# Attention scores on TensorE: both mask products first, then products that alternate between the lower and the upper 64 rows

## The chip, the cores and the metric

The kernel runs on one core of a Trainium2 chip. The metric is the device time of one execution in microseconds; the kernel before has a median of 1713.04 us over three runs (1706.88 to 1721.42). Below, a "half" is half of the 16 heads of one tile of tokens.

## What is computed

64 images of 37 tokens (36 patches and a class token) and 256 features pass through a patch embedding, an attention layer, a mixture of experts with the best expert per token, a Mamba-2 block and a second mixture with the two best experts. Only the attention layer is touched by the change. Cut to it, the reference is:

```python
q = (x @ Wq).reshape(N, S, 16, 64).transpose(0, 2, 1, 3)      # k and v likewise
logits = jnp.einsum('nhid,nhjd->nhij', q, k) * scale + causal
attn = jax.nn.softmax(logits, axis=-1)
out = jnp.einsum('nhij,nhjd->nhid', attn, v)
out = out.transpose(0, 2, 1, 3).reshape(N, S, 1024) @ Wo + bo
h = h + out
```

## The kernel before, in words

Three images make a tile of TT = 111 tokens, and there are NT = 22 tiles. Each stage of the program (embedding, attention, first experts, Mamba, second experts) is a block with a barrier behind it, so what attention gains or loses shifts all that follows.

In the attention block each engine runs its own list of steps for every tile, in a software pipeline that `run` writes out: a pair `(lag, step)` means that in turn t the step works on tile t - lag. The steps stand in the order in which the engine issues them, and semaphores tie the engines together. TensorE's list for a turn is: `values(0)` (tile t-2), `output` (t-4), `turn(0)` (t-3), `values(1)` (t-2), `turn(1)` (t-3), **`scores(0)`** (t-2), `turn(2)`, `mix(0)`, `turn(3)` (all t-3), **`scores(1)`** (t-2), `mix(1)` (t-3), and in every second turn `queries_keys` for two tiles. Turns without `queries_keys` are called short here, turns with it long.

The names that matter:

- `qk` holds queries and keys, transposed: a chunk of 128 partitions is two heads, one in partitions 0 to 63 (p = 0) and one in partitions 64 to 127 (p = 1). A score product of one head (line 577) therefore contracts over 64 partitions, with 111 columns of weights and 111 of moving data, all in float32. The profile has two records for each of these products.
- `psS[0:TT, hf, p, 0:4*TT]` receives the scores: half hf has two PSUM buffers of 512 floats for each partition, one for p = 0 and one for p = 1, with four heads side by side in each. A mask product (line 571: the identity times `mask`, bf16, 444 columns) fills a buffer first, and the four score products add to it.
- VectorE's `shift(hf)` takes the row maximum from `psS` into `top` (line 684) and writes the shifted scores to `s` (line 688). ScalarE takes the exponential (line 666); VectorE divides by the sum (lines 698 to 702).
- `turn(q)` transposes four heads of the probabilities into `psT` (line 588); ScalarE's `keep_pT` copies them to `pT` (line 648). `psT` is a single buffer, so each `turn` waits for the copy of the one before.
- `mix(hf)` multiplies with the values into `psO` (line 604): 111 partitions are contracted, and the two heads of a pair go to the lower and the upper 64 output partitions, one after the other. ScalarE keeps the rounded part as `oTh` (line 657) and VectorE's `rest(hf)` the remainder as `oTl` (line 711). `mix(1)` waits for `rest(0)`; `output` (line 536, into `psO`) waits for `rest(1)`.
- VectorE's list for a turn is: `add`, `shift(0)`, `rest(0)`, `shift(1)`, `rest(1)`, `scale(0)`, `scale(1)`, statistics.

Of the kernel before, what the change touches and what calls it, by code (L numbers as in the profile page):

```python
# [68 lines left out]
def reused(eng, sem, i, depth, per=1, extra=0):  # L69

    if isinstance(i, int) and i < depth:
        return
    eng.wait_ge(sem, (i - depth + 1) * per + extra)
# [377 lines left out]
def attention(g, weights, split):  # L451
# [4 lines left out]
    with ExitStack() as c:  # L456
# [44 lines left out]
        def qk_unit(t, n):  # L501
            return n if isinstance(t, int) and t == 0 else t * 6 - 2 + n
# [18 lines left out]
        def _(pe):  # L521
# [44 lines left out]
            def scores(hf):  # L566
                def fn(i, k):
                    pe.wait_ge(proj_freed, qk_unit(i if k % 2 == 0 else i - 1, 7) + 1)
                    reused(pe, shifted, i, 1, 2, hf - 1)
                    for p in range(2):  # L570
                        nc.tensor.matmul(psS[0:TT, hf, p, 0:4 * TT], identb[0:TT, 0:TT], mask[0:TT, :],
                                         start=True, stop=False)
                        for j in range(4):
                            ch = hf * 4 + j
                            q = qk[64 * p:64 * p + 64, (k // 2) % 2, ch, (k % 2) * TT:(k % 2 + 1) * TT]
                            kk = qk[64 * p:64 * p + 64, (k // 2) % 2, KI + ch, (k % 2) * TT:(k % 2 + 1) * TT]
                            mm = nc.tensor.matmul(psS[0:TT, hf, p, j * TT:(j + 1) * TT], q, kk,  # L577
                                                  start=False, stop=j == 3)
                    mm.then_inc(scores_done, 1)
                return fn  # L580
# [1401 lines left out]
```

## Time and profile before

| | before |
|---|---|
| median of 3 runs | 1713.04 us |
| lowest to highest | 1706.88 to 1721.42 us |
| span of the profiled execution | 1710.1 us |
| TensorE (PE) busy in it | 1412.1 us, 83% |
| weight loads (PEld) | 1259.9 us, 74% |
| VectorE (DVE) busy | 1008.6 us, 59% |
| ScalarE (ACT) busy | 848.9 us, 50% |

The profile comes from one execution. PE stands for matmuls and PEld for the loads of their stationary operand. The page cuts the span into 40 equal slices; PEclk is TensorE's granted clock in tenths of full speed (9 is 0.9 or more). A row of the windows gives the stretch, its length, then busy time with the number of instructions for PE, PEld, DVE, ACT and POOL, then the mean granted clock, the DMA share and GB/s; a window of one line's instructions has PE and PEld alone. A wait is: who waited, for whom, us in total, times, longest. A row of the timeline gives the start, the time from the first start to the last end of a merged group, the engine, the line and the instruction, the partitions x columns, how many records are merged and, in brackets, the idle time ahead of it and what ended it. Matmuls overlap in such rows, so the distance from one row's start to the next row's start is the time that a group takes up on the engine.

### The profile page before, as it was taken

The numbers are of one execution on the slowest core, as the hardware profiler recorded it, in microseconds if no ns is written. First come the engines' busy times: TensorE is split into PE (matmuls) and PEld (weight loads), VectorE is DVE, ScalarE is ACT, GpSimd is POOL, SyncE is SP. The second block draws the span as 40 slices with busy tenths as digits, with TensorE's granted clock in tenths as the row PEclk, the third lists the DMA queues.
The fourth block names the chain that finished last, engine by engine and source line by source line (L and its number), as shares of the span: only waits on it lengthen the run. The fifth ranks groups of instructions, "written<-read, shape, count | busy, mean of one in ns | idle before, by whom it ended". The sixth has DMA issues, their size and how long they took to land. (4 is left out here: it accounts for less than half of the span.)

```text
span 1710.1 us, 32615 instructions
## 1 busy us (share of the span) xinstructions
PE 1412.1 (83%) x10510; PEld 1259.9 (74%) x10510; DVE 1008.6 (59%) x1804; ACT 848.9 (50%) x1776; POOL 430.3 (25%) x516
## 2 busy tenths in 40 slices
PE   7789999999996638999557898889864499999991
PEld 5678888888885538899556776667654499999991
DVE  3525555555555635454556789999756455545555
ACT  0233434343442116767356766666422277777780
POOL 1310000000001412222213465555430122222223
PEclk9899999999997559999858999999987699999995
DMA  7300000000001236666300000000000444454426
GB/s 237 86 1 2 1 1 1 1 0 0 0 0 45 81 124 239 211 220 212 83 1 1 1 1 1 0 0 0 1 29 31 170 155 153 134 173 155 146 55 177
DMA packets 63059, 125.24 MB, mean 73 GB/s; under 512 B 19197, under 2 KB 46106, under 8 KB 55049
## 3 DMA queue, kind: packets, MB, share of 16 engines
q1 hardware_dynamic: 51376, 100.76, 18.3%
q0 software_dynamic: 6720, 18.36, 3.4%
q10 hardware_dynamic: 4888, 5.20, 0.9%
q8 instruction: 39, 0.64, 0.1%
q14 instruction: 36, 0.29, 0.1%
HBM read 189.47 MB, written 16.60 MB: 121 GB/s over the span
## 5 line engine op out<-in xcount | busy, mean ns | idle before, releaser
L1800 PE MATMUL ffn_ps<-ffn_xbT,ffn_w 128*128 128x128 f32 x2240 | 276.0, 284 | 23.3 <-DMA ffn_bias<-in_b 23.2
L1800 PEld LDWEIGHTS ffn_ps<-ffn_xbT,ffn_w 128*128 128x128 f32 x2240 | 268.9, 200 | 26.6 <-issue 26.5
L1866 DVE TENSOR_TENSOR ffn_hid_low<-ffn_hid,ffn_hid_high 128x1024 fp32r<-128x1024 f32 x70 | 85.8, 1225 | 236.0 <-ACT ffn_hid_high L1842 236.0
L1836 ACT ACTIVATE ffn_hid<-ffn_ps,ffn_bias 128x128 f32<-128x128 f32 x560 | 159.2, 369 | 123.4 <-PE ffn_ps L1800 123.3
L1871 DVE TENSOR_TENSOR ffn_w_low<-ffn_w,ffn_w_high 128x2048 fp32r<-128x2048 f32 x70 | 160.4, 2292 | 39.8 <-ACT ffn_w_high L1848 39.8
L1813 PE MATMUL ffn_ps<-ffn_w_high,ffn_hid_high 128*128 128x256 f32 x560 | 166.4, 297 | 13.4 <-issue 6.7
L1709 POOL DMA_INDIRECT ffn_y_rows<-ffn_yb,ffn_target x70 | 69.1, 987 | 375.5 <-DVE ffn_yb L1860 375.5
L1813 PE MATMUL ffn_ps<-ffn_w_high,ffn_hid_low 128*128 128x256 f32 x560 | 160.4, 286 | 0.0
L1813 PE MATMUL ffn_ps<-ffn_w_low,ffn_hid_high 128*128 128x256 f32 x560 | 160.3, 286 | 0.0
L1396 DVE SCALAR_TENSOR_TENSOR m_acc<-m_raw,conv_w,m_acc 128x111 f32<-128x111 f32 x396 | 148.7, 443 | 12.2 <-ACT m_acc L1325 10.6
L1848 ACT ACTIVATE ffn_w_high<-ffn_w 128x2048 fp32r<-128x2048 f32 x70 | 133.0, 1900 | 1.8 <-DMA ffn_w<-in_W 1.8
L1813 PEld LDWEIGHTS ffn_ps<-ffn_w_high,ffn_hid_high 128*128 128x128 f32 x560 | 108.9, 194 | 18.2 <-issue 17.6
L684 DVE TENSOR_REDUCE top<-psS 111x8 f32<-111x888 f32 x44 | 47.6, 1082 | 121.7 <-PE psS L577 121.7
L1813 PEld LDWEIGHTS ffn_ps<-ffn_w_low,ffn_hid_high 128*128 128x128 f32 x560 | 109.3, 195 | 0.0
L1813 PEld LDWEIGHTS ffn_ps<-ffn_w_high,ffn_hid_low 128*128 128x128 f32 x560 | 109.2, 195 | 0.0
L1700 POOL DMA_INDIRECT ffn_xb<-ffn_x_rows,ffn_source x70 | 68.1, 973 | 142.5 <-POOLq L96 103.3
L648 ACT ACTIVATE pT<-psT 111x444 f32<-111x444 f32 x88 | 47.4, 539 | 109.6 <-PE psT L588 109.2
L1226 PE MATMUL psC<-m_xs,wx 128*128 128x111 f32 x528 | 82.8, 323 | 18.6 <-DVE after_r L1378 12.5
L1226 PEld LDWEIGHTS psC<-m_xs,wx 128*128 128x128 f32 x528 | 78.6, 235 | 21.9 <-issue 14.3
L513 POOL CAST xh<-xT 128x444 fp32r (+1 forms) x11 | 6.1, 552 | 342.0 <-PE psP L536 339.9
L577 PE MATMUL psS<-qk 64*111 64x111 f32 x704 | 90.4, 269 | 0.0
L577 PEld LDWEIGHTS psS<-qk 64*111 64x111 f32 x704 | 74.9, 173 | 19.4 <-issue 19.4
(253 smaller groups left out, 3409.0 us busy)
## 6 DMA issues: line engine op xcount, KB each, us to landing
ffn_w<-in_W SPq DMA_DIRECT2D x140, 1024.0 KB
ffn_bias<-in_b SPq DMA_DIRECT2D x70, 128.0 KB
patches<-in_patchesT SPq DMA_DIRECT2D x22, 333.0 KB
ffn_yg<-ffn_y_rows SPq DMA_DIRECT2D x21, 288.0 KB, 5.0
ffn_x_rows<-xr SPq DMA_DIRECT2D x22, 111.0 KB
ffn_x_rows<-ln_xn SPq DMA_DIRECT2D x22, 111.0 KB
out<-h SPq DMA_DIRECT2D x7, 288.0 KB
ffn_xb<-ffn_x_rows,ffn_source POOLq DMA_INDIRECT x70, 3.7
```

The source lines that it names most:

```text
L577: mm = nc.tensor.matmul(psS[0:TT, hf, p, j * TT:(j + 1) * TT], q, kk, start=False, stop=j == 3)
L684: nc.vector.tensor_reduce(tv.rearrange("q (p j) -> q p j", p=2), src, AX.X, ALU.max)\
L1226: mm = nc.tensor.matmul(psC[:, u % 2, half * TT:(half + 1) * TT], wx[:, kc, ch * 128:(ch + 1) * 128], xs[:, k, kc, :], start=kc == 0, stop ...
L1396: ins = nc.vector.scalar_tensor_tensor(out=dst, in0=src, scalar=conv_w[:, ch, tap:tap + 1], in1=dst, op0=ALU.mult, op1=ALU.add)
L1700: pool.indirect_dma_start(xb[:, b % 2, j, :], None, self.x_rows, bass.IndirectOffsetOnAxis(ap=self.source[:, at:at + 1], axis=0))\
L1709: pool.indirect_dma_start(self.y_rows, bass.IndirectOffsetOnAxis(ap=self.target[:, at:at + 1], axis=0), yb[:, d % 2, j, :], None).then_inc ...
L1800: mm = nc.tensor.matmul(ps1[:, (s * NU + u) % 4, q * BLOCK:(q + 1) * BLOCK], w1[:, s, kc, f * 128:(f + 1) * 128], xbT[:, s, kc, :], start= ...
L1813: mm = nc.tensor.matmul(ps2[:, (s * SUB + j) % 2, 0:D], x[:, s, f, j * 128:(j + 1) * 128], w[:, s, f, :], start=f + m == 0, stop=f == KF - ...
L1836: ins = nc.scalar.activation(hid[:, f, :], ps1[:, (s * NU + u) % 4, q * BLOCK:(q + 1) * BLOCK], ACT.Silu, bias=bias1[:, s, f:f + 1])
L1848: nc.scalar.activation(w2h[:, s, :, :], w2[:, s, :, :], ACT.Copy).then_inc(w2_high, 1)
L1866: nc.vector.tensor_tensor(hidl[:, k % 2, :, :], hid[:, :, :], hidh[:, k % 2, :, :].bitcast(F32), ALU.subtract).then_inc(hid_low, 1)
L1871: nc.vector.tensor_tensor(w2l[:, k % 2, :, :], w2[:, k % 2, :, :], w2h[:, k % 2, :, :].bitcast(F32), ALU.subtract).then_inc(w2_low, 1)
```

## The change

The two mask products of a half are issued together, ahead of all score products. The eight score products then run over j outside and p inside, so that each one uses the other half of the array's rows than its neighbour, and the other PSUM buffer. The last product is the same as before (j = 3, p = 1), and the single signal `scores_done` stays on it. No instruction is added or removed, and no wait is changed.

```diff
                     for p in range(2):
                         nc.tensor.matmul(psS[0:TT, hf, p, 0:4 * TT], identb[0:TT, 0:TT], mask[0:TT, :],
                                          start=True, stop=False)
-                        for j in range(4):
-                            ch = hf * 4 + j
+                    for j in range(4):
+                        ch = hf * 4 + j
+                        for p in range(2):
                             q = qk[64 * p:64 * p + 64, (k // 2) % 2, ch, (k % 2) * TT:(k % 2 + 1) * TT]
                             kk = qk[64 * p:64 * p + 64, (k // 2) % 2, KI + ch, (k % 2) * TT:(k % 2 + 1) * TT]
                             mm = nc.tensor.matmul(psS[0:TT, hf, p, j * TT:(j + 1) * TT], q, kk,
```

TensorE's order in one turn of the steady part, before: from `turn(1)` over `scores(0)`, `turn(2)`, `mix(0)`, `turn(3)`, `scores(1)` to `mix(1)` (psT is the transposes' buffer, psO that of `mix`, psS that of the scores; the sizes are weight columns x moving columns or partitions x columns as the listing has them).

```order
260 L588 MATMUL psT<-ident,s 111x111 x4
261 L571 MATMUL psS<-mask,identb 111x444
262 L577 MATMUL psS<-qk 111x111 x4
263 L571 MATMUL psS<-mask,identb 111x444
264 L577 MATMUL psS<-qk 111x111 x4
265 L588 MATMUL psT<-ident,s 111x111 x4
266 L604 MATMUL psO<-pT,v 64x111 x8
267 L588 MATMUL psT<-ident,s 111x111 x4
268 L571 MATMUL psS<-mask,identb 111x444
269 L577 MATMUL psS<-qk 111x111 x4
270 L571 MATMUL psS<-mask,identb 111x444
271 L577 MATMUL psS<-qk 111x111 x4
```

The same place of the changed kernel (its line numbers from 578 on are one higher):

```order
256 L589 MATMUL psT<-ident,s 111x111 x4
257 L571 MATMUL psS<-mask,identb 111x444 x2
258 L578 MATMUL psS<-qk 111x111 x8
259 L589 MATMUL psT<-ident,s 111x111 x4
260 L605 MATMUL psO<-pT,v 64x111 x8
261 L589 MATMUL psT<-ident,s 111x111 x4
262 L571 MATMUL psS<-mask,identb 111x444 x2
263 L578 MATMUL psS<-qk 111x111 x8
```

In each half the mask product of p = 1 has moved ahead of four score products, and the two runs of four have become one run of eight that alternates. What stands around them is in the same order as before. The other engines' instructions and order are the same.

## Rows read from the trace of the kernel before

**Rows 1.** The page: TensorE's clock in 40 slices of 42.75 us.
```profile
PEclk9899999999997559999858999999987699999995
```

**Rows 2.** Windows: the attention stage, and the stage behind it.
```profile
107.00:548.00 441.00, 431.58 (x3595) 374.37 (x3593) 242.69 (x329) 174.24 (x300) 14.46 (x18) 0.98 0.00 1
548.00:720.00 172.00, 109.11 (x801) 105.05 (x802) 87.93 (x209) 68.83 (x146) 48.16 (x71) 0.73 0.47 162
```

**Rows 3.** Waits from 107 to 548: us in total, times, longest.
```profile
PE psO L536 <- DVE oTl L711: 6.7, 13, 1.9
DVE top L684 <- PE psS L577: 121.7, 44, 19.0
```

**Rows 4.** The same window, PE and PEld of line 577 alone, then of line 571.
```profile
107.00:548.00 441.00, 90.42 (x704) 74.90 (x704) 0.98 0.00 1
107.00:548.00 441.00, 32.94 (x88) 11.44 (x88) 0.98 0.00 1
```

**Rows 5.** Timeline of PE, from `turn(1)` to `turn(3)` of one turn.
```profile
408.11 0.55 PE L588 MATMUL psT<-ident,s 111*111 111x111 f32 x4
408.50 0.35 PE L571 MATMUL psS<-mask,identb 111*111 111x444 bf16 x1
408.78 1.03 PE L577 MATMUL psS<-qk 64*111 64x111 f32 x8
409.74 0.40 PE L571 MATMUL psS<-mask,identb 111*111 111x444 bf16 x1
410.06 1.03 PE L577 MATMUL psS<-qk 64*111 64x111 f32 x8
411.02 0.64 PE L588 MATMUL psT<-ident,s 111*111 111x111 f32 x4
411.59 0.99 PE L604 MATMUL psO<-pT,v 111*64 111x111 f32 x16
412.51 0.64 PE L588 MATMUL psT<-ident,s 111*111 111x111 f32 x4
```

**Rows 6.** Timeline of PE: two products with 512 columns, one behind the other.
```profile
402.36 0.39 PE L536 MATMUL psP<-Wv_low,xh 128*111 128x512 f32 x1
402.59 0.39 PE L536 MATMUL psP<-Wv_high,xl 128*111 128x512 f32 x1
```

**Rows 7.** Timeline of PEld: loads of eight score records, and the first of `mix(0)`.
```profile
408.78 0.85 PEld L577 LDWEIGHTS psS<-qk 64*111 64x111 f32 x8 [0.24 <-issue]
...
411.59 0.20 PEld L604 LDWEIGHTS psO<-pT,v 111*64 111x64 f32 x4
```

**Rows 8.** Timeline of DVE: `shift(0)`, `rest(0)`, start of `shift(1)`, end of the turn.
```profile
411.22 1.08 DVE L684 TENSOR_REDUCE top<-psS 111x8 f32<-111x888 f32 x1 [4.20 <-PE psS L577]
412.43 1.08 DVE L688 TENSOR_TENSOR s<-psS,top 111x888 f32<-111x888 f32 x1
413.43 0.61 DVE L711 TENSOR_TENSOR oTl<-psO,oTh 128x444 fp32r<-128x444 f32 x1
415.61 1.08 DVE L684 TENSOR_REDUCE top<-psS 111x8 f32<-111x888 f32 x1 [1.58 <-PE psS L577]
...
423.72 0.42 DVE L719 TENSOR_TENSOR h<-h,psO 111x256 f32 x1
```

**Rows 9.** Timeline of ACT: the copies of `psT`, and that of `psO`.
```profile
408.80 0.53 ACT L648 ACTIVATE pT<-psT 111x444 f32<-111x444 f32 x1
...
412.62 0.54 ACT L657 ACTIVATE oTh<-psO 128x444 fp32r<-128x444 f32 x1 [0.39 <-PE psO L604]
413.18 0.54 ACT L648 ACTIVATE pT<-psT 111x444 f32<-111x444 f32 x1
```

**Rows 10.** Timeline of PE: `mix(1)`, and the first product of `output`.
```profile
415.50 0.99 PE L604 MATMUL psO<-pT,v 111*64 111x111 f32 x16
...
418.39 0.37 PE L536 MATMUL psO<-Wo_high,oTh 128*111 128x256 f32 x1 [0.32 <-DVE oTl L711]
```

**Rows 11.** Window of one short turn, from `turn(0)` to the next `turn(0)`.
```profile
406.33:421.30 14.97, 14.65 (x122) 11.92 (x121) 8.69 (x11) 5.93 (x10) 1.52 (x2) 1.00 0.00 0
```

## The prediction

> **What bounds the kernel now.** I read the page first. TensorE is the busiest engine (83% of the span), and its clock shows a 9 in every slice of the attention stage but the last, a 7 that also holds what comes behind (slices 3 to 13) [rows 1]. The windows show that stage, 107 to 548 us: of 441.0 us TensorE has matmuls in flight for 431.6 (98%), at a mean granted clock of 0.98, so nearly all of it at the full level of 2.4 GHz; VectorE works 242.7 us (55%) and ScalarE 174.2 us (40%) [rows 2]. The table of waits agrees: TensorE's largest wait for anybody is 6.7 us (13 times, `output` for the remainder `oTl`), while VectorE waits 121.7 us for scores, all 44 times [rows 3]. So this stage is as long as TensorE's list, and the barrier behind it hands on what TensorE saves.
>
> What to see in the timeline [rows 5] is how long each group holds the engine, from its start to the start of the next.
>
> - Four transposes hold it 0.39 us (408.11 to 408.50) when the same array shape stands before and behind them: 0.097 us for each. Two steps on, the same four between score products and `mix` hold it 0.57 us (411.02 to 411.59). The difference, **0.18 us, is the price of one change of shape**. It has two parts. The group's own extent grows from 0.55 to 0.64 us: 0.09 for a weight load that nothing covers. The other 0.09 us is a gap at the end, before the next group's first load.
> - Eight records of score products (four products) hold it 0.96 us (408.78 to 409.74). That is 0.09 us of uncovered load, eight records at 0.097 us (0.78) and 0.09 us of gap behind them.
> - Sixteen records of `mix` hold it 0.92 us (411.59 to 412.51): **twice the records in the same time**. Its neighbours go to different halves of the array's columns, and the records run two at a time, in eight slots of 0.097 us, plus 0.05 for a shorter first load and 0.09 of gap.
>
> A half of the scores thus costs 411.02 - 408.50 = 2.52 us: mask 0.28, scores 0.96, mask 0.32, scores 0.96. There are 44 (88 mask records, two for each half; 704 score records, sixteen for each half) [rows 4], so 110.9 us, a quarter of the stage.
>
> **The change, part by part.**
>
> *Both masks first.* Between shapes the old order changes four times in each half (mask to scores, scores to mask, mask to scores, scores to transposes), the new one twice. One change into scores (0.18 us) goes, and one into a mask (0.09 of gap and about 0.05 of load, since its row holds 0.32 against 0.28 for the first mask, which has no uncovered load). Now the second mask follows the first. No row shows two 444-column masks in a row; the nearest is a pair with 512 columns, 0.23 us apart [rows 6], and 0.23 x 444/512 = 0.20. Bounds: not under 0.28 - 0.09 = 0.19, the mask's own streaming, and not over 0.32, what it holds today. The last mask keeps its 0.28. Masks: 0.60 becomes 0.48.
>
> *Alternating halves.* The trace of before has no neighbours on different row halves. The upper bound is 16 records one at a time: 0.09 + 16 x 0.097 + 0.09 = 1.73 us. The lower bound is today's `mix`, 0.92 us. I take two at a time with today's longer first load: 0.09 + 8 x 0.097 + 0.09 = 0.96 us, because `mix` is the nearest row in every way: float32, 111 moving columns, two records for a product, neighbours on separate parts of the array. Its weight loads are quick enough for that: four lie within 0.20 us [rows 7], though they have 64 columns where a score product has 111. The two PSUM buffers of a half are separate, so neighbours don't write to the same one. Scores: 1.92 becomes 0.96.
>
> *Sum for a half:* 2.52 becomes 0.48 + 0.96 = 1.44, a saving of 1.08 us; of it about 0.78 is from running in pairs and 0.30 from fewer changes of shape. Times 44: **47.5 us** (34.3 and 13.2).
>
> A rule of the Trainium skill is of interest here. "TensorE: Matmul & The Clock Gate", Part 3, "The mechanism", says that a weight load overlaps a running matmul only when it goes to another row group. By that rule each record today would pay its load openly, 0.09 + 0.097 us, and the eight would hold the engine about 1.5 us, so that the alternation would win far more. The row says 0.96 us, and eight loads lie in 0.85 us beneath eight matmuls of the same rows [rows 5, 7]: the measurement decides, and the sum doesn't use the rule.
>
> *Does another wait take its place?* I follow the order behind each shortened half, with times from the start of `turn(2)`, 411.02 before.
> - `turn(2)` needs the copy of `psT`, which ends at 409.33 (408.80 + 0.53) [rows 9]. The new `turn(2)` would come at 408.50 + 1.44 = 409.94: 0.6 us to spare.
> - `mix(1)` needs `rest(0)`, which ends at 414.04, 3.02 us after `turn(2)` starts [rows 8]; it hangs on `shift(0)`, thus on the scores, and moves with them. `mix(1)` starts 4.48 us after `turn(2)` today (415.50) and 3.40 after it then: **0.38 us to spare, the tightest place**. It also needs the fourth copy, which ends at 413.72, 2.70 us after [rows 9].
> - VectorE's second `shift` starts when `scores(1)` ends; today it idles 1.58 us for that, then 0.50 [rows 8]. It isn't late.
> - `output` waits 0.32 us for `rest(1)` at 418.39 [rows 10]. `rest(1)` follows `scores(1)` by VectorE's own work, and `mix(1)` and `values(0)` between are untouched, so this wait stays as it is and isn't paid twice.
> - A short turn shrinks from 14.97 us (from one `turn(0)` to the next) [rows 11] to 12.81. VectorE's work from 411.22 to 424.14 is 12.92 with the wait of 1.58 in it; with 0.50 it is 11.84, still less.
>
> So I charge nothing for new waits, and name 0.3 us a tile (6.6 us) as what it would cost if the place with 0.38 us lacked that much.
>
> **The rivals.**
>
> *A. The halves don't run together.* The chain of scores stays at 1.73 us and only the masks and changes of shape pay: 0.30 x 44 = 13.2 us, about 1700. For it: no row shows two row halves at once, and a load of 111 columns takes 0.09 us, so two loads one after the other would fill 0.18 us, as long as two records take now. Against it: `mix` shows two matmuls at once, at twice the rate of the scores, and nothing in it shows its loads as the limit [rows 5]; but these are shorter loads. The same page of the Trainium skill, Part 2, step 1, gives the array one read port for stationary and one for moving data, which read strictly would give this rival; no row here shows it for row halves.
>
> *B. They run together in part,* with a slot of 0.145 us for two instead of 0.097. Half of the 0.78 us: 0.39 + 0.30 = 0.69 us x 44 = 30 us, about 1683. Only the longer loads speak for it.
>
> *C. Each step to the other half of the rows costs like a change of shape* (slower). Eight products make seven such steps in a half; at 0.18 us they cost 1.26, against 0.30 saved: 0.96 x 44 = 42 us more, about 1755. It turns from gain to loss at 0.30/7 = 0.04 us a step. For it: changes of shape are dear in this very stretch. Against it: `mix` steps to and fro as often, with no gap [rows 5]. "TensorEngine Tiling (Array Packing)", Key Properties, in the Trainium skill says that changing the mode drains the array and changing the tile doesn't; `mix` agrees.
>
> *D. TensorE's clock falls to 1.2 GHz for stretches of the stage,* since it works less in them, or more of the stage behind it (mean clock 0.73 [rows 2]) is slow. Against it: the clock is full in the slices of the stage [rows 1] although `mix`, which alternates already, stands in each turn of it. If a tenth of the 390 us left ran at half the rate, that would add some 40 us and leave about 1705.
>
> **How the numbers follow.** The profiled execution has a span of 1710.1 us, 2.9 below the median of the runs, within their spread; I take the difference as it is. 1710.1 - 47.5 = 1662.6, plus 2.9: **1666 us**. Its own range: a saving from 43 (slots or masks somewhat slower) to 49.5 us (`mix`'s rate and 0.19 us a mask) with the runs' spread of -6 to +8 gives about 1657 to 1679, and 1686 with 6.6 us of new waits. Chances: this 0.78, A 0.10, B 0.04, C 0.05, D 0.03. The range to hold 8 in 10 covers the first with its waits and B: 1655 to 1690. About 1% (17 us) is what a measurement of this kernel can tell from no change: the forecast and B lie beyond it (0.82), A and D mostly within (0.12), C beyond it on the other side with the rest (0.06).
>
> **What would show it right or wrong.** In the changed profile the two masks should start 0.20 us apart, and sixteen score records should hold the engine 0.96 us, with an extent near 1.04; 1.7 would mean A, 3 us C. The merged busy time of the score line should fall from about 90 us to about 46. A half should take 1.44 us, and the attention stage 393 us at a clock of 0.98. `mix(1)` should not appear among the waits for line 711, and the wait of `output` should stay near 7 us. What VectorE waits for scores should fall by about 40 us. The prediction fails if the slot of two records is over 0.12 us, if `mix(1)` starts to wait, or if later stages change by more than a few us.

## The result and the profile after

The changed kernel has a median of 1667.12 us (1661.03 to 1673.58, 4 runs), the kernel before, with a fourth run added, 1711.52 us (1706.88 to 1721.42). The ratio is 0.9726, with a 95% interval from 0.9684 to 0.9768: 44 us less, where 47 were forecast (1666 us). The profiled execution has a span of 1662.0 us; the sum had 1662.6.

The page of the changed kernel, TensorE's part: it works 50 us less than before (1412.1), and the clock shows a 9 in each slice of the stage (the stage is now slices 3 to 12).

```profile
PE 1362.2 (82%) x10510; PEld 1219.4 (73%) x10510; DVE 1009.8 (61%) x1804; ACT 850.1 (51%) x1776; POOL 437.2 (26%) x516
PEclk9899999999995598999568989998986799999995
```

The windows of the changed kernel: the attention stage, then the same stretch for PE and PEld of the score products alone, then for the masks alone. They answer to [rows 2, 4].

```profile
107.00:500.00 393.00, 380.25 (x3606) 332.51 (x3605) 244.62 (x351) 175.05 (x301) 15.34 (x20) 1.00 0.00 1
107.00:500.00 393.00, 45.51 (x704) 37.73 (x704) 1.00 0.00 1
107.00:500.00 393.00, 23.74 (x88) 10.00 (x88) 1.00 0.00 1
```

The same 704 score records cover 45.5 us instead of 90.4. The stage has the same instructions as before, in 393 us; the counts of records (3606, before 3595) differ by what lies at the edges of the stretch and by a few records that a trace lacks.

TensorE's timeline over the place of [rows 5], in another short turn (line numbers from 578 on are one higher):

```profile
390.32 0.55 PE L589 MATMUL psT<-ident,s 111*111 111x111 f32 x4
390.71 0.54 PE L571 MATMUL psS<-mask,identb 111*111 111x444 bf16 x2
391.18 1.03 PE L578 MATMUL psS<-qk 64*111 64x111 f32 x16
392.14 0.64 PE L589 MATMUL psT<-ident,s 111*111 111x111 f32 x4
392.71 0.99 PE L605 MATMUL psO<-pT,v 111*64 111x111 f32 x16
393.63 0.64 PE L589 MATMUL psT<-ident,s 111*111 111x111 f32 x4
394.10 0.54 PE L571 MATMUL psS<-mask,identb 111*111 111x444 bf16 x2
394.57 1.03 PE L578 MATMUL psS<-qk 64*111 64x111 f32 x16
395.54 0.99 PE L605 MATMUL psO<-pT,v 111*64 111x111 f32 x16
```

Both masks hold the engine 0.47 us (390.71 to 391.18), and sixteen score records 0.96 us (391.18 to 392.14): the time that eight of them took before. A half takes 1.43 us instead of 2.52. The row of the loads shows that sixteen weight loads now lie in 0.86 us, where eight lay in 0.85 [rows 7]:

```profile
391.17 0.86 PEld L578 LDWEIGHTS psS<-qk 64*111 64x111 f32 x16 [0.33 <-issue]
```

So the loads run in pairs too. VectorE's timeline behind the first half, for [rows 8]:

```profile
392.34 1.08 DVE L685 TENSOR_REDUCE top<-psS 111x8 f32<-111x888 f32 x1 [0.98 <-PE psS L578]
393.55 1.08 DVE L689 TENSOR_TENSOR s<-psS,top 111x888 f32<-111x888 f32 x1
394.55 0.61 DVE L712 TENSOR_TENSOR oTl<-psO,oTh 128x444 fp32r<-128x444 f32 x1
395.65 1.08 DVE L685 TENSOR_REDUCE top<-psS 111x8 f32<-111x888 f32 x1 [0.49 <-PE psS L578]
```

`rest(0)` ends at 395.16 and `mix(1)` starts at 395.54: 0.38 us to spare, as forecast. VectorE's idle time ahead of the second `shift` shrank from 1.58 to 0.49. The waits of the changed kernel from 107 to 500 us, for [rows 3]:

```profile
DVE top L685 <- PE psS L578: 74.9, 43, 18.1
...
PE psO L536 <- DVE oTl L712: 7.1, 13, 1.9
PE psT L589 <- ACT pT L649: 1.4, 2, 0.7
PE psO L605 <- DVE oTl L712: 0.8, 1, 0.8
```

`output` waits 7.1 us where it waited 6.7. `mix` waits for the remainder once, 0.8 us; it does so in the last turn, which has no score products to cover it, and there it waited 0.6 us for a copy before. No new wait took the place of the work saved.

**Where 48.1 us of span went.** The stage can be cut at its first mask and at the start of the `mix(1)` that follows the last scores. First mask to that `mix(1)`: 108.29 to 525.68 before, 110.25 to 479.88 after, 417.39 and 369.63 us, **47.8 less**. The other parts nearly cancel: the embedding in front takes 2.0 us longer, the last turns 5.1 us less, and all stages behind 2.8 us more. The last turns are windows of the kernel before (first row) and of the changed kernel (second row):

```profile
525.68:547.40 21.72, 16.43 (x113) 14.67 (x112) 10.22 (x16) 5.49 (x9) 0.00 (x0) 0.69 0.00 0
```

```profile
479.88:496.50 16.62, 11.17 (x114) 9.89 (x112) 10.22 (x16) 5.51 (x9) 0.00 (x0) 1.00 0.00 1
```

The same work took 16.43 us of TensorE at a mean granted clock of 0.69 and 11.17 us at 1.00. The changed kernel once more, below, needed 20.2 us for the stretch at a clock of 0.75. Of the experiments below, masks first without alternation needed 21.7 us at 0.69, and one row half and runs of two 16.7 us each at 1.00. So the stretch goes by the clock that an execution happened to get, and it is no part of the gain. The first part repeats far better: from the first mask to that `mix(1)` the changed kernel took 369.6 us in both of its profiled executions.

### The profile page after: what moved, and what is told of

The parts are those of the page before. It is cut to its first block and busy times, and to the rows that moved or that the text cites. A ratio compares the mean times of both kernels' runs of the same rounds, so it can differ in the third digit from the quotient of the medians.

```text
span 1662.0 us, 32615 instructions
## 1 busy us (share of the span) xinstructions
PE 1362.2 (82%) x10510; PEld 1219.4 (73%) x10510; DVE 1009.8 (61%) x1804; ACT 850.1 (51%) x1776; POOL 437.2 (26%) x516
## 5 line engine op out<-in xcount | busy, mean ns | idle before, releaser
L1801 PE MATMUL ffn_ps<-ffn_xbT,ffn_w 128*128 128x128 f32 x2240 | 272.5, 282 | 23.9 <-DMA ffn_bias<-in_b 23.8
L1801 PEld LDWEIGHTS ffn_ps<-ffn_xbT,ffn_w 128*128 128x128 f32 x2240 | 265.4, 198 | 27.0 <-issue 26.9
L1814 PEld LDWEIGHTS ffn_ps<-ffn_w_high,ffn_hid_high 128*128 128x128 f32 x560 | 109.9, 196 | 17.1 <-issue 16.6
L685 DVE TENSOR_REDUCE top<-psS 111x8 f32<-111x888 f32 x44 | 47.6, 1082 | 74.9 <-PE psS L578 74.9
L649 ACT ACTIVATE pT<-psT 111x444 f32<-111x444 f32 x88 | 47.5, 540 | 84.6 <-PE psT L589 84.3
L638 ACT ACTIVATE qk<-psP 128x444 f32<-128x444 f32 x88 | 47.7, 542 | 60.9 <-PE psP L536 59.6
L400 PE MATMUL psE<-tok_wT,patches 128*111 128x256 f32 x264 | 65.2, 402 | 13.1 <-DMA patches<-in_patchesT 11.8
```

The lines of the kernel that those rows point to most:

```text
L400: mm = nc.tensor.matmul(psE[0:TT, k % 2, 0:D], patches[:, k, kc, :], wT[:, kc, :], start=kc == 0, stop=kc == KP - 1)
L638: nc.scalar.activation(qk[:, (k // 2) % 2, 2 * n:2 * n + 2, :], psP[:, n % 2, 0:4 * TT].rearrange("p (c t) -> p c t", c=2), ACT.Copy).then ...
L1801: mm = nc.tensor.matmul(ps1[:, (s * NU + u) % 4, q * BLOCK:(q + 1) * BLOCK], w1[:, s, kc, f * 128:(f + 1) * 128], xbT[:, s, kc, :], start= ...
L1814: mm = nc.tensor.matmul(ps2[:, (s * SUB + j) % 2, 0:D], x[:, s, f, j * 128:(j + 1) * 128], w[:, s, f, :], start=f + m == 0, stop=f == KF - ...
```

## The experiments

All kernels keep the rest of the program. Beside the run times, which differ by some tenths of a per cent from run to run, I read the length of a short turn (from one `turn(0)` to the next) and how long sixteen score records hold TensorE. In all these executions the short turns ahead of the last two repeat within 0.03 us, but for one kernel where it is said. Edits are shown against the changed kernel.

**The changed kernel again**, on the chip of the first three experiments.

> The changed kernel once more, on the chip of the three others. Every theory: 12.81 us a short turn, 1662 us of span, ratio about 0.973.

Ratio 0.9735 (0.9697 to 0.9774), span 1662.2 us. Window of one short turn:

```profile
303.59:316.39 12.80, 12.45 (x122) 10.16 (x121) 8.70 (x11) 5.94 (x10) 1.53 (x2) 1.00 0.01 1
```

**Only one half of the rows.** Order and buffers of the changed kernel, but both heads of a pair are read from partitions 0 to 63. The kernel thus computes the scores of p = 0 twice and leaves out those of p = 1.

```diff
-q = qk[64 * p:64 * p + 64, ...]
-kk = qk[64 * p:64 * p + 64, ...]
+q = qk[0:64, ...]
+kk = qk[0:64, ...]
```

> The order and the buffers of the changed kernel, but p = 1 also reads partitions 0 to 63 of qk, so all products use the lower half of the rows (its scores for p = 1 are those of p = 0). Theory: it is the two row halves that let records run in pairs, so the gain of the alternation is gone: like masks first alone, 14.38 us a short turn, ratio 0.992. Rival (the pairing comes from writing to two PSUM buffers in turn): 12.81 us a short turn, ratio 0.973.

Ratio 0.9912 (0.9885 to 0.9938). Timeline of its TensorE, a half of the scores and what follows, the loads of these scores, and the window of that short turn:

```profile
321.27 0.54 PE L571 MATMUL psS<-mask,identb 111*111 111x444 bf16 x2
321.74 1.81 PE L578 MATMUL psS<-qk 64*111 64x111 f32 x16
323.48 0.64 PE L589 MATMUL psT<-ident,s 111*111 111x111 f32 x4
...
321.74 1.63 PEld L578 LDWEIGHTS psS<-qk 64*111 64x111 f32 x16 [0.33 <-issue]
```

```profile
319.10:333.44 14.34, 14.00 (x122) 11.71 (x121) 8.70 (x11) 5.93 (x10) 1.53 (x2) 1.00 0.00 1
```

Sixteen records hold the engine 1.74 us (1.73 was the sum's bound for one at a time). Writing to two buffers in turn is not enough for pairs; the two halves of the rows are needed. This splits the gain: a short turn has two halves of the scores, so (14.97 - 14.34)/2 = 0.31 us of each half are from fewer changes of shape and (14.34 - 12.81)/2 = 0.77 from running in pairs. The sum had 0.30 and 0.78.

**Masks first, no alternation.**

```diff
-for j in range(4):
-    ch = hf * 4 + j
-    for p in range(2):
+for p in range(2):
+    for j in range(4):
+        ch = hf * 4 + j
```

> Both masks first, then four products of p = 0 and four of p = 1: no alternation. Theory (pairs on two row halves bring 0.78 us a half, fewer changes of shape 0.30): a turn takes 14.98 - 2 x 0.30 = 14.38 us in the short turns, sixteen score records hold TensorE 1.73 us, and the kernel takes about 13 us less than before (ratio 0.992). Rival (the order of the masks is what matters, the alternation little): as fast as the changed kernel, 12.81 us a short turn and ratio 0.973.

Both theories missed: the ratio is 0.9829 (0.9790 to 0.9868), twice the gain that was expected of it.

```profile
316.62 0.54 PE L571 MATMUL psS<-mask,identb 111*111 111x444 bf16 x2
317.09 1.51 PE L578 MATMUL psS<-qk 64*111 64x111 f32 x16
318.53 0.64 PE L589 MATMUL psT<-ident,s 111*111 111x111 f32 x4
```

```profile
314.45:328.20 13.75, 13.41 (x122) 11.12 (x121) 8.70 (x11) 5.92 (x10) 1.53 (x2) 1.00 0.00 1
```

The sixteen records hold TensorE 1.44 us, not 1.74. The first row below shows the score records that have started by 317.54, the second those in flight between 317.55 and 317.60:

```profile
317.09 0.64 PE L578 MATMUL psS<-qk 64*111 64x111 f32 x4
317.37 0.55 PE L578 MATMUL psS<-qk 64*111 64x111 f32 x4
```

Up to 317.54 four records have started. At 317.57, one slot of 0.097 us after the fourth, two start together: the fifth of the eight of p = 0 and the first of p = 1. The order has a single step from one row half to the other, and yet the two run side by side over the last four records of p = 0. Something is taken in ahead.

**Runs of two:** p goes 0 0 1 1 0 0 1 1.

```diff
-for j in range(4):
-    ch = hf * 4 + j
-    for p in range(2):
+for p, j in ((p, j) for u in (0, 2) for p in range(2) for j in (u, u + 1)):
+        ch = hf * 4 + j
```

> The row halves alternate after every second product (0 0 1 1 0 0 1 1) instead of every one. Theory, with records issued strictly in order and each half of the rows busy 0.194 us with a product: only products at a change of half meet, the eight take five times 0.194 us instead of four, so sixteen records hold TensorE about 0.09 + 0.97 + 0.09 = 1.15 us, a short turn takes 13.2 us, and the kernel gains about 39 us (ratio 0.977). Rival (each half has a queue of its own that runs ahead): no difference to the changed kernel, 0.96 us and 12.81. Rival (no pairing across runs): 1.73 us and 14.38.

Ratio 0.9752 (0.9704 to 0.9801). It lies between two of the theories:

```profile
307.49 0.54 PE L571 MATMUL psS<-mask,identb 111*111 111x444 bf16 x2
307.96 1.12 PE L578 MATMUL psS<-qk 64*111 64x111 f32 x16
309.01 0.64 PE L589 MATMUL psT<-ident,s 111*111 111x111 f32 x4
```

```profile
305.33:318.29 12.96, 12.62 (x122) 10.33 (x121) 8.69 (x11) 5.93 (x10) 1.53 (x2) 1.00 0.00 1
```

The run times can't tell this kernel from the changed one (0.9735); the trace can. 1.05 us is one more 0.09 than the changed kernel's 0.96. Strict issue in order (1.15) is out, and so is a deep queue for each half (0.96). From these two runs I formed a theory: TensorE issues in order, takes in **one product that waits behind the running one of its row half**, and stops at the next one; and a half that had fallen idle pays its weight load openly, 0.09 us. For masks first: p = 0 runs its first product, takes in the second, and lets the third in when the second starts; only when the third product starts does the fourth go in and p = 1 begin. That is after four records, so twelve slots of 0.097 and one more open load: 0.09 + 1.16 + 0.09 + 0.09 = 1.43 us (measured 1.44). For runs of two: eight slots and one more open load, 1.05 us (measured 1.05).

**An uneven order** to test that: 0 0 0 1 0 1 1 1.

```diff
-for j in range(4):
-    ch = hf * 4 + j
-    for p in range(2):
+for p, j in ((0, 0), (0, 1), (0, 2), (1, 0), (0, 3), (1, 1), (1, 2), (1, 3)):
+        ch = hf * 4 + j
```

> Row halves in the order 0 0 0 1 0 1 1 1. Masks first alone (0 0 0 0 1 1 1 1) saved twice what strict issue in order allows: the second half's first record started beside the fifth record of the first. Theory: TensorE takes in one product that waits behind the running one of its row half, and stops only at the next. Then the eight products take ten slots of 0.097 us plus 0.09 for one more uncovered load: sixteen records hold it 1.24 us, a short turn takes 13.4 us, about 1686 us of run time. Rival (nothing is taken in ahead of a running product): twelve slots, 1.44 us, 13.8 us a short turn. Rival (the two row halves have deep queues of their own): 0.96 to 1.05 us, 12.8 to 13.0 us, as fast as the changed kernel.

```profile
311.70 0.54 PE L571 MATMUL psS<-mask,identb 111*111 111x444 bf16 x2
312.17 1.32 PE L578 MATMUL psS<-qk 64*111 64x111 f32 x16
313.42 0.64 PE L589 MATMUL psT<-ident,s 111*111 111x111 f32 x4
```

```profile
309.54:322.90 13.36, 13.04 (x123) 10.73 (x122) 8.70 (x11) 5.93 (x10) 1.53 (x2) 1.00 0.00 1
```

1.25 us and a short turn of 13.36, against 1.24 and 13.4 expected; the rivals had 1.44 and at most 1.05. The run time was 1685.77 us (two runs; ratio 0.9887, 0.9843 to 0.9930) where 1686 was expected, but that agreement is luck. Turns shorter by 1.61 us make 35 us in 22 turns, and the stage shows them: 381.9 us from its first mask to the `mix(1)` behind the last scores, against 417.4. From 1707.17 us, the kernel before on this chip, that would give 1672. In the profiled execution the stages behind took 8.6 us longer than in that of the kernel before (1171.3 against 1162.7), and nothing in this edit touches them.

The theory fits all four orders, but only this one was forecast by it. Each product is two records, so one waiting product can't be told from three waiting records: both give the same times in all four.

**The tightest place.** Two additions of 111 x 444 ahead of `rest(0)` delay what `mix(1)` waits for, in the changed kernel and in the kernel before. Their result is used by nobody.

```diff
+                    if hf == 0:
+                        for n in range(2):
+                            nc.vector.tensor_tensor(idle[0:TT, n, :], mask_f32[0:TT, :], mask_f32[0:TT, :], ALU.add)
                     nc.vector.tensor_tensor(oTl[:, k % 2, at, :], ...
```

> The changed kernel with two extra VectorE additions of 111 x 444 (about 0.6 us each, written to a buffer that nobody reads) ahead of rest(0). Theory: mix(1) has 0.38 us to spare behind rest(0), so 1.2 us of delay makes it wait 0.8 us in each of 22 turns, 18 us in all; mix(1) appears among the waits for the remainder; short turn 13.6 us; ratio about 0.984. Rival (VectorE's list has slack elsewhere and the place isn't tight): no change, ratio 0.973.

> The kernel before with the same two extra additions. Theory: there mix(1) has 1.46 us to spare, so 1.2 us cost nothing: short turn 14.98 us, ratio 1.00. Rival (VectorE's work counts for the time in itself): as much longer as the changed kernel is with the additions, some 18 us, ratio 1.010.

In the changed kernel with the delay, VectorE's timeline and the `mix(1)` that follows it, then its waits from 107 to 520 us:

```profile
315.07 1.14 DVE L715 TENSOR_TENSOR idle<-mask_f 111x444 f32<-111x444 f32 x2
316.13 0.61 DVE L716 TENSOR_TENSOR oTl<-psO,oTh 128x444 fp32r<-128x444 f32 x1
```

```profile
316.89 0.99 PE L606 MATMUL psO<-pT,v 111*64 111x111 f32 x16 [0.77 <-DVE oTl L716]
```

```profile
PE psO L606 <- DVE oTl L716: 16.4, 22, 1.9
PE psO L537 <- DVE oTl L716: 2.8, 2, 1.6
```

In the turn shown the wait is 0.77 us, as expected (0.8); it is about that in 12 of the 22 waits, 0.58 us in nine, and 1.9 in the last turn. The total is smaller than expected. The ratio, 0.9814 (0.9776 to 0.9851), doesn't show this, since it leaves room for the 0.984 that was expected. The turns show it: short ones take 13.11 us at first and 13.30 later, against 12.81, where 13.6 was expected. So the delay costs less than 18 us: 11.3 by the waits (16.4 + 2.8 against 0.8 + 7.1), and 12.2 from the first mask to the `mix(1)` behind the last scores (381.8 against 369.6). The spans differ by 8.4 (1670.4 against 1662.0), with what the other parts happened to take in it. The reason is in the second row of waits: `output` now waits 2.8 us where it waited 7.1. In the changed kernel it waited 0.35 us in each short turn; here that wait is gone, since the later `mix(1)` and `values(0)` fill what it used to idle, and only the last turns have some. My expectation counted the first wait and forgot that it eats the next. In the kernel before the same additions cost nothing in the steady turns: the window of a short turn reads as [rows 11] does. Only in the last turn does `mix(1)` wait for the remainder, 1.9 us. The ratio is 1.0028 (0.9994 to 1.0063):

```profile
327.87:342.85 14.98, 14.66 (x123) 11.93 (x122) 9.77 (x13) 5.92 (x10) 1.53 (x2) 1.00 0.00 1
```

**One change of shape less.** On top of the change, `mix(0)` follows the score products at once and `turn(2)` comes behind it, and `values(1)` is split to cover the copies of `psT`. TensorE's list is shown; ScalarE's follows it.

```diff
-[(2, values(0)), (4, output), (3, turn(0)), (2, values(1)), (3, turn(1)), (2, scores(0)),
- (3, turn(2)), (3, mix(0)), (3, turn(3)), (2, scores(1)), (3, mix(1)), (0, queries_keys)]
+[(2, values(0)), (4, output), (3, turn(0)), (2, values_part(0)), (2, masks(0)),
+ (3, turn(1)), (2, scores(0)), (3, mix(0)), (3, turn(2)), (2, values_part(1)),
+ (2, masks(1)), (3, turn(3)), (2, scores(1)), (3, mix(1)), (0, queries_keys)]
```

> On top of the change: mix(0) follows the score products at once, turn(2) comes behind it; values(1) is split in two, three products ahead of the masks of scores(0) and three between turn(2) and the masks of scores(1), so that each copy of psT still has some 1.08 us of other work above it (it needs 0.85); ScalarE's list follows. Shapes change six times a turn instead of seven. Theory: 0.18 us less in each turn (short turn 12.63 us instead of 12.81), 4 us in all, ratio to the kernel before about 0.971. Rival: the copies of psT or the remainder for mix(1) come too late in the new order, and TensorE waits by its table of waits for them; then it is as fast as the changed kernel or slower.

```profile
301.96:314.60 12.64, 12.29 (x122) 10.31 (x121) 8.70 (x11) 6.05 (x10) 1.52 (x2) 1.00 0.00 1
```

The short turn is 0.17 us shorter, as expected (0.18); the long turns shrink by 0.11 us, so the stage gains about 3 us and not 4. No wait for the remainder by `mix` comes up, and `output` waits 7.0 us as before. Span 1657.6 us and median 1661.85 are the lowest of all kernels here, but the ratio to the kernel before is 0.9749 (0.9721 to 0.9777), not apart from the changed kernel's 0.9726 and 0.9735. What was gained is seen in the trace and is too small for the run times to tell.

Not tried: the two row halves into one PSUM buffer. So no run shows whether the pairs need separate buffers too.

## Why the prediction came out as it did

- **What bounds the stage:** right. TensorE's list set it; 47.8 us less of it made the program 48.1 us shorter in the profiled execution.
- **Changes of shape and masks, 0.30 us a half:** right (0.31 by the kernel on one row half). Two masks hold 0.47 us where 0.48 was worked out, with the second mask's share taken from the 512-column pair.
- **Pairs, 0.78 us a half:** right (0.77). The range that the trace of before left open was 0.92 to 1.73 us, and the 0.96 us that was worked out after the pattern of `mix` is what came. Rival A (1.73) is what one row half gives, not two, and its argument from the longer loads fails, as sixteen of them lie in 0.86 us; rival B (part of the gain) and rival C (a step costs like a change of shape) would both show in the 0.96 us and don't.
- **No new wait:** right, with the spare time at `mix(1)` as worked out (0.38 us). The price put on it, 0.3 us a tile if the place lacked that much, was too high: a lack there isn't paid in full, as the delayed kernel shows: some of it comes back at `output`.
- **Rival D, the clock:** it didn't fall in the stage (1.00, where the window before had 0.98 with the slow last turns in it). But the last turns before had run at 0.69, and the prediction left the clock of the last turns out of the sum. It was worth 5.1 us in the profiled execution, and 4.8 us went the other way outside the stage. So the sum's 1662.6 and the span's 1662.0 agree more closely than the working deserves; what it really hit is the 47.8 us against 47.5.
- **What VectorE waits for scores** fell by 46.8 us (121.7 to 74.9), not by about 40. VectorE's work is the same and the turn is shorter, so what TensorE saved had to come off its waiting.
- **The rule on weight loads** (the Trainium skill, "TensorE: Matmul & The Clock Gate", Part 3, "The mechanism"), that a load overlaps a running matmul only when it goes to another row group, was left out of the sum, and it doesn't hold here: the kernel on a single row half still has sixteen loads, in 1.63 us, beneath sixteen matmuls of the same rows at 0.097 us each, so a load overlaps a running matmul there as well. By the rule they would have held TensorE for some three microseconds (an estimate, 16 x 0.187 us); they held it for 1.74.
- **How TensorE issues** is where my model was wrong, though the change doesn't touch on it: strict order, one running product for each half and none waiting behind it. Alternating one by one needs no taking in ahead, so the forecast didn't depend on it; two of the experiments' expectations did, and missed.

## What to carry to other kernels

Where small products contract over 64 partitions, look how long a group holds TensorE from its start to the next group's start, and compare it with a group that already uses two parts of the array: here the order alone halved the time for each record, with data in both row halves and the two halves' products going to separate PSUM buffers. Count changes of array shape as well, 0.14 to 0.18 us each here, and put products of one shape together. Before counting on the whole gain, follow each wait behind the shortened group and write down how much it has to spare; the smallest (0.38 us here) is where a further saving would begin to be lost in part.

## What the runs showed of the hardware

- Two float32 products on different halves of the rows run side by side, loads and all, in the time of one: sixteen records in 0.96 us, against 1.74 on one half.
- Eight products on two row halves took 0.96 us alternating, 1.05 in runs of two, 1.25 in the uneven order and 1.44 in runs of four. All four fit a TensorE that issues in order and takes in one product (or three records) to wait behind the running one of its row half. The queue itself isn't seen, and only the 1.25 was forecast by this theory.
- A row half that has fallen idle pays 0.09 us for an open weight load when it starts again.
- With one change of array shape less, a short turn took 0.17 us less and a long one 0.11.
- The granted clock of the last turns of the stage was between 0.69 and 1.00, with 21.7 to 16.6 us for the same work; the changed kernel itself had 1.00 in one execution and 0.75 in another. Ahead of them, the short turns of a kernel repeat within hundredths of a microsecond (the changed kernel with the delay apart), so small effects are read there and not in the run times.
